# First mixture-of-experts layer of a two-layer decoder: every row through every expert, against 35 tiles of routed rows

**Profiler page.** The page is one execution under the profiler, slowest core; times in us unless marked ns, Lnnn a source line. Parts: engine busy times, 40 slices in busy tenths (PEclk is TensorE's granted clock), DMA queues, the critical chain, the costliest instruction groups (busy, mean ns, idle before and its releaser), DMA issues. The chain is left out here.

```text
span 1578.6 us, 43229 instructions
## 1 busy us (share of the span) xinstructions
PE 1439.2 (91%) x16097; PEld 1109.6 (70%) x16097; DVE 1027.8 (65%) x1711; ACT 835.2 (53%) x1319; POOL 668.8 (42%) x735
## 2 busy tenths in 40 slices
PE   7888998889999987779999999999999999986884
PEld 4445666678998846447777777777777777766774
DVE  4334555578778649567777777777777777738562
ACT  5553332332232237536666666666666666656671
POOL 2300000378778636553344334443444334413763
PEclk9979999999999999979999999999999999998997
DMA  3064996131110010175655566556655565422212
GB/s 83 23 177 130 253 235 145 41 112 64 43 66 23 15 34 2 41 171 135 158 130 129 131 156 141 128 127 148 156 123 128 138 156 134 110 65 82 58 48 87
DMA packets 65765, 170.76 MB, mean 108 GB/s; under 512 B 15072, under 2 KB 37206, under 8 KB 65680
## 3 DMA queue, kind: packets, MB, share of 16 engines
q1 hardware_dynamic: 60688, 154.13, 39.7%
q10 hardware_dynamic: 2688, 11.78, 2.8%
q0 software_dynamic: 2304, 3.68, 0.8%
HBM read 87.73 MB, written 6.32 MB: 60 GB/s over the span
## 5 line engine op out<-in xcount | busy, mean ns | idle before, releaser
L2015 DVE TENSOR_REDUCE hat_tops<-banks 128x1 f32<-128x500 f32 x672 | 439.3, 676 | 153.9 <-PE banks L1760 153.1
L1888 ACT ACTIVATE hat_pb<-banks 125x896 f32<-125x896 f32 x384 | 340.2, 916 | 221.3 <-PE banks L1779 216.3
L1760 PE MATMUL banks<-hat_kh,hat_qm 128*128 128x500 f32 x672 | 299.1, 464 | 4.3 <-DVE hat_tops L2015 3.3
L1779 PEld LDWEIGHTS banks<-hat_q,hat_k 128*125 128x125 f32 x1536 | 219.8, 189 | 74.1 <-ACT hat_pb L1888 31.8
L1779 PE MATMUL banks<-hat_q,hat_k 128*125 128x224 f32 x1536 | 250.7, 286 | 15.5 <-ACT hat_pb L1888 9.1
L1957 POOL CAST hat_kh<-hat_kf 128x500 fp32r<-128x500 f32 x96 | 58.4, 609 | 399.3 <-ACT hat_kf L1901 384.1
L1770 PE MATMUL banks<-hat_pb,hat_vs 125*27 125x168 f32 (+1 forms) x6144 | 166.9, 261 | 0.1
L1770 PEld LDWEIGHTS banks<-hat_pb,hat_vs 125*27 125x27 f32 (+1 forms) x6144 | 132.0, 98 | 44.0 <-issue 24.3
L1760 PEld LDWEIGHTS banks<-hat_kh,hat_qm 128*128 128x128 f32 x672 | 128.4, 193 | 43.5 <-DVE hat_tops L2015 28.9
L1325 ACT ACTIVATE ffn_rg<-banks 128x448 f32<-128x448 f32 x128 | 69.7, 545 | 162.8 <-PE banks L1258 162.7
L1963 POOL TENSOR_TENSOR hat_kl<-hat_kf,hat_kh 128x500 fp32r<-128x500 f32 x96 | 119.5, 1272 | 1.4 <-DMA hat_k<-hat_kh 1.4
(11 more groups left out here) (357 smaller groups left out, 2697.1 us busy)
## 6 DMA issues: line engine op xcount, KB each, us to landing
hat_k<-hat_kh SPq DMA_DIRECT2D x256, 187.5 KB, 4.7
hat_ct<-ctxT SPq DMA_DIRECT2D x32, 750.0 KB, 6.2
hat_k<-hat_kl SPq DMA_DIRECT2D x128, 187.5 KB, 4.5
ctx_cx<-ctx SPq DMA_DIRECT2D x32, 672.0 KB
ctx_cd<-ctxT ACTq DMA_DIRECT2D x15, 750.0 KB, 6.9
ffn_cb<-expert_weights SPq DMA_DIRECT2D x8, 896.0 KB, 4.1
moe_raw<-Mw SPq DMA_DIRECT2D x18, 256.0 KB, 3.5
ctx_cx<-ctx SPq DMA_DIRECT2D x32, 78.0 KB
```

Of the source, the lines that this page charges most:

```text
L1760: peak_out.inc(nc.tensor.matmul(g.bank(PK + m % 2)[:, 0:SB], qm[u][:].rearrange("p h i -> p (h i)")[:, r * 128:r * 128 + 128], kh[u][:, c ...
L1779: mm = nc.tensor.matmul(g.bank(2 * (t % 2) + j // 2)[0:SW, (j % 2) * QW:(j % 2 + 1) * QW], k3[u][:, j, t * SW:(t + 1) * SW], q3[u][:, j, : ...
L1888: exped.inc(nc.scalar.activation(pb[t % 6][:].rearrange("p (n i) -> p n i", n=2), g.ps[0:SW, 2 * (t % 2):2 * (t % 2) + 2, 0:2 * QW], ACT.E ...
L2015: peaked.inc(v.tensor_reduce(tops[:, r, n:n + 1], g.bank(PK + m % 2)[:, 0:SB], AX_X, ALU.max))
```

**Old kernel.**

- time, median of 3: 1590.21 us (1580.11 to 1596.01)
- the profiled execution's own time: 1580.43 us
- its span: 1578.6 us
- TensorE matmul busy in it: 1439.2 us (91%)
- VectorE / ScalarE / GpSimd busy: 1027.8 / 835.2 / 668.8 us
- mean granted TensorE clock: 0.967

**Reference program.**

```python
x = x + L0_attn(layernorm(x))
x = x + L0_xattn(layernorm(x), ctx)
x = x + L0_ffn(layernorm(x))          # <- this one
x = x + L1_attn(layernorm(x))
x = x + L1_xattn(layernorm(x), ctx)
x = x + L1_ffn(layernorm(x))

def L0_ffn(xt):                       # xt [1792, 128]
    scores = softmax(einsum('td,ed->te', xt, Wr))
    k_scores, k_ids = top_k(scores, 2)
    k_w = k_scores / (k_scores.sum(-1, keepdims=True) + eps)
    combine = sum(one_hot(k_ids, 8) * k_w[..., None], axis=1)
    g = einsum('td,efd->etf', xt, Wg)  # 8 experts, 512 wide
    u = einsum('td,efd->etf', xt, Wu)
    h = relu(g) * u
    out_e = einsum('etf,edf->etd', h, Wd)
    return einsum('te,etd->td', combine, out_e)
```

**Change tried.**

`experts_relu` and its helper go. `experts0` now stores the normalised rows, works out a list of places (class `Dispatch`, which the last layer already had; it is moved up unchanged except for the buffer in the first line of the diff), and walks 35 tiles of 128 rows, each belonging to one expert: an expert's rows are padded to a multiple of 128. All 24 weight matrices are loaded and split in two ahead of the tiles and stay on chip. TensorE reads a tile's expert from a small table into a register and addresses the weights with it. A tile's output rows go back by an indirect DMA to a table in memory, and at the end two rows of it for each row of the stream are joined by matmuls with diagonal matrices of the two shares. In `Dispatch`, the methods that do the listing are `on_pe_tally`, `on_pe_places`, `lay_out`, `on_pe_list` and `name`; `bases`, which is new, rounds each expert's count up to whole tiles in some twelve small VectorE operations. The transposed product changes sides: rows are now the stationary operand of the up matmuls, and the hidden tile is transposed before the down matmuls.

```diff
+        self.lanes, self.lane_row = g.spare[:, 1, :].bitcast(BF16).rearrange("p (n i) -> p n i", i=128), sb("lane_row", [128, 128], BF16)
...
-        self.lanes, self.lane_row = sb("lanes", [128, 2 * TT, 128], BF16), sb("lane_row", [128, 128], BF16)
...
+def experts0(g):
...
+    TILES, RAWS, SPLIT, OUTS, AHEAD = 2 * TT + E - 1, 6, 6, 4, 8
+    SETS = 3 * E
+    DVE_FIRST, DVE_LAST = (8, 9, 10), (20, 21, 22, 23)
+    BY_POOL = [k for k in range(SETS) if k not in DVE_FIRST + DVE_LAST]
+    BY_DVE = DVE_FIRST + DVE_LAST
+    GROUPS = [(0, 4), (4, 8), (8, 12), (12, 14)]
...
+        up_high, up_low, down_both = (sb(n, [128, E * 2 * F], F32R) for n in ("up_high", "up_low", "down_both"))
+        raw = [sb(f"raw{u}", [128, F]) for u in range(RAWS)]
+        rows = sb("rows", [128, TILES, D])
+        back = [[rows[:, k * TT + a:k * TT + b, :] for k in range(2)] for a, b in GROUPS]
+        pick = Dispatch(g, ctx, "top0", g.w["FWrT"][:], TILES)
...
+                for k in range(SETS):
+                    e, m = divmod(k, 3)
+                    if k >= RAWS:
+                        sp.wait_ge(*w_low_of(k - RAWS))
+                    source = g.d[("FWgT", "FWuT", "FWdT")[m]][e]
+                    sp.dma_start(raw_part(k), source if m < 2 else source.rearrange("(f p) d -> p f d", p=128)).then_inc(raw_in[k % RAWS], 16)
+                    if k == 12:
+                        for i, (a, b) in enumerate(GROUPS):
+                            sp.wait_ge(rows_kept, i + 1)
+                            sp.dma_start(g.rows[a * 128:b * 128].rearrange("(t p) d -> p t d", p=128), rows[:, a:b, :]).then_inc(rows_stored, 16)
+                sp.wait_ge(rows_stored, 16 * len(GROUPS))
+                for u in range(OUTS):
+                    sp.wait_ge(out_sent[u], 16 * ((TILES - u + OUTS - 1) // OUTS))
+                for i, (a, b) in enumerate(GROUPS):
+                    for k in range(2):
+                        source = g.token_rows0[k * NT + a * 128:k * NT + b * 128].rearrange("(t p) d -> p t d", p=128)
+                        sp.dma_start(back[i][k], source).then_inc(back_in[i], 16)
             @block.gpsimd
             def _(pool):
...
+                nc.gpsimd.memset(rows[:], 0.0).then_inc(cleared, 1)
+                def subtract(k):
+                    pool.wait_ge(*w_high_of(k))
+                    nc.gpsimd.tensor_tensor(low_part(k), raw_part(k), high_part(k).bitcast(F32), ALU.subtract).then_inc(w_low_pool, 1)
+                for k in range(SPLIT):
+                    pool.wait_ge(raw_in[k % RAWS], 16)
+                    pool.sem_inc(rounding, 1)
+                    nc.gpsimd.tensor_copy(high_part(k), raw_part(k)).then_inc(w_high_pool, 1)
+                    subtract(k)
+                for k in BY_POOL[SPLIT:]:
+                    subtract(k)
+                def fetch(t):
+                    nc.gpsimd.indirect_dma_start(out=rows[:, t, :], out_offset=None, in_=g.rows, in_offset=bass.IndirectOffsetOnAxis(ap=pick.fetch_id[:, t:t + 1], axis=0),
+                                                 bounds_check=NT - 1, oob_is_err=False).then_inc(rows_in[t], 16)
+                def send(t):
+                    pool.wait_ge(out_kept, t + 1)
+                    nc.gpsimd.indirect_dma_start(out=g.token_rows0, out_offset=bass.IndirectOffsetOnAxis(ap=pick.send_id[:, t:t + 1], axis=0),
+                                                 in_=ow[t % OUTS][:], in_offset=None, bounds_check=2 * NT - 1, oob_is_err=False).then_inc(out_sent[t % OUTS], 16)
+                pool.wait_ge(rows_stored, 16 * len(GROUPS))
+                pool.wait_ge(pick.named, 2)
+                for t in range(AHEAD):
+                    fetch(t)
+                for t in range(TILES):
+                    if t + AHEAD < TILES:
+                        fetch(t + AHEAD)
+                    send(t)
             @block.tensor
             def _(pe):
...
+                norm.on_pe(pe, lambda c: pick.on_pe_logits(g.bank(4), (0, 3, 7, 10)[c], (3, 7, 10, TT)[c]))
+                for i, (a, b) in enumerate(GROUPS):
+                    if i == 3:
+                        pe.wait_ge(rows_kept, 1)
+                    for t in range(a, b):
+                        mm = nc.tensor.transpose(g.bank(i % 3)[:, (t - a) * D:(t - a + 1) * D], g.xn[:, t * 128:t * 128 + 128], c_["ident"])
+                    mm.then_inc(rows_out, 1)
+                pe.wait_ge(norm.logged, CH)
+                pe.wait_ge(rows_kept, len(GROUPS))
+                pick.on_pe_tally(pe, g.bank(3))
+                pick.on_pe_places(pe, g.bank(2))
+                pick.on_pe_list(pe, g.bank(3))
+                pe.wait_ge(pick.named, 2)
+                pe.wait_ge(dealt, 1)
+                def weights_of(t):
+                    return pe.value_load(expert[0:1, t:t + 1], min_val=0, max_val=(E - 1) * 2 * F)
+                def turn(t):
+                    pe.wait_ge(rows_in[t], 16)
+                    if t:
+                        pe.wait_ge(x_low, t)
+                    nc.tensor.transpose(g.bank(6)[:, 0:128], rows[:, t, :], c_["ident"]).then_inc(turned, 1)
+                def up_part(t):
+                    at = weights_of(t)
+                    pe.wait_ge(x_low, t + 1)
+                    if t >= 2:
+                        pe.wait_ge(made, t - 1)
+                    for n in range(2):
+                        out = g.bank(2 * (t % 2) + n)
+                        wide = bass.ds(at + n * F, F)
+                        nc.tensor.matmul(out, xh[t % 2][:], up_high[:, wide], start=True, stop=False, skip_group_check=True)
+                        nc.tensor.matmul(out, xl[t % 2][:], up_high[:, wide], start=False, stop=False, skip_group_check=True)
+                        mm = nc.tensor.matmul(out, xh[t % 2][:], up_low[:, wide], start=False, stop=True, skip_group_check=True)
+                    mm.then_inc(up, 1)
+                def turn_h(t):
+                    pe.wait_ge(made, t + 1)
+                    if t >= 2:
+                        pe.wait_ge(low, t - 1)
+                    for f in range(FT):
+                        mm = nc.tensor.transpose(g.bank(4 + t % 2)[:, f128(f)], hf[t % 2][:, f128(f)], c_["ident"])
+                    mm.then_inc(h_out, 1)
+                def down_part(t):
+                    at = weights_of(t)
+                    pe.wait_ge(high, t + 1)
+                    pe.wait_ge(low, t + 1)
+                    if t:
+                        pe.wait_ge(out_kept, t)
+                    for f in range(FT):
+                        nc.tensor.matmul(g.bank(7)[:, 0:256], hh[t % 2][:, f128(f)], down_both[:, bass.ds(at + f * 256, 256)], start=(f == 0), stop=False, skip_group_check=True)
+                        mm = nc.tensor.matmul(g.bank(7)[:, 0:128], hl[t % 2][:, f128(f)], down_both[:, bass.ds(at + f * 256, 128)], start=False, stop=(f == FT - 1), skip_group_check=True)
+                    mm.then_inc(down, 1)
+                turn(0)
+                pe.wait_ge(w_low_pool, len(BY_POOL))
+                pe.wait_ge(w_low_dve, len(BY_DVE))
+                for t in range(TILES):
+                    if t + 1 < TILES:
+                        turn(t + 1)
+                    up_part(t)
+                    if t >= 1:
+                        turn_h(t - 1)
+                    if t >= 2:
+                        down_part(t - 2)
+                turn_h(TILES - 1)
+                down_part(TILES - 2)
+                down_part(TILES - 1)
+                pe.wait_ge(lots_made, 2)
+                pe.wait_ge(made, TILES)
+                for i, (a, b) in enumerate(GROUPS):
+                    pe.wait_ge(back_in[i], 32)
+                    for t in range(a, b):
+                        for k in range(2):
+                            mm = nc.tensor.matmul(g.bank(i)[:, (t - a) * 128:(t - a + 1) * 128], back[i][k][:, t - a, :], lots[k][:, t, :],
+                                                  start=(k == 0), stop=(k == 1))
+                    mm.then_inc(joined, 1)
...
+                pick.on_act_exp(act)
+                act.wait_ge(cleared, 1)
+                for i, (a, b) in enumerate(GROUPS):
+                    act.wait_ge(rows_out, i + 1)
+                    nc.scalar.copy(rows[:, a:b, :], g.bank(i % 3)[:, 0:(b - a) * D].rearrange("p (t d) -> p t d", d=D)).then_inc(rows_kept, 1)
+                def cast(k):
+                    act.wait_ge(raw_in[k % RAWS], 16 * (k // RAWS + 1))
+                    nc.scalar.copy(high_part(k), raw_part(k)).then_inc(w_high_act, 1)
+                for k in range(SPLIT, 11):
+                    cast(k)
+                pick.on_act_tally(act, g.bank(3))
+                for k in range(11, 14):
+                    cast(k)
+                pick.on_act_marks(act)
+                for k in range(14, SETS):
+                    cast(k)
+                def keep_high(t):
+                    act.wait_ge(turned, t + 1)
+                    if t >= 2:
+                        act.wait_ge(up, t - 1)
```

(155 more changed lines are left out.)

306 lines of the change are left out of this document (103 added, 203 removed).

**After the run.** Faster: a run takes 5.4% less time than it did.

The changed kernel took 1501.06 us (median of 4 runs, 1495.87 to 1504.68) against 1585.53 us for the kernel before (median of 4 runs): 84.5 us less, ratio 0.9457 with a 95% interval of 0.9394 to 0.952. The forecast was 1528 us.

The account below looks back on a forecast made before the run. TensorE was taken to bound the changed stage: 48 us front + 130 loop + 20 tail = 198 against 259, about 60 less, so 1588 becomes 1528 us. Range 1496 to 1560 in 8 of 10 cases.

Parts of the forecast that it names:

- TensorE is the limit, and a tile costs it 2.8 us: Changed stage's tile loop: TensorE bounds it; up 1.45 us, down 0.8, transposes 0.55, so 2.8 us a tile.
- Two register loads a tile stop TensorE's queue, 0.8 us a tile with the clock's ramp: Tile loop: an allowance of 0.8 us a tile, backed by no row, within 35 x 3.7 = 130 us.
- The first tile 48 us after the start: Front of the changed stage: listing, first fetch and weight splits run serially, putting the first tile at 48 us.
- The tail takes 20 us: Last down matmul to stage end: a send, its landing, the reload and a 9.4 us join, about 20 us.
- GpSimd's fetch and send, 2.6 us, just under TensorE: Tile loop: GpSimd issues a fetch and a send per tile, 1.3 us each, 2.6 us, just under TensorE.
- The two ends of the subtraction: Changed stage: 198 us against 259 before, about 60 us less, taken from 1588 to give 1528 us.
- The way to the other side: Tile loop: register loads drain TensorE's queue, 5.6 us a tile, loop 196, time about 1594; slower by over 1%: 0.03.

**Why the forecast had the limit right and the gain too small.**

The forecast was 60 us less, and 84.5 us were measured. The time fell within the range given, at its lower end, and that is in part luck: of the terms for the changed stage one was 23.8 us too high and another 5.6 us too low.

**Main cause of the outcome: TensorE's work in the layer.** The kernel before sent every row through all eight experts, 1152 matmuls 0.21 us apart, 247 us with hardly a gap. The changed kernel computes 35 tiles at 2.83 us, 99 us, and TensorE was without a gap in its steady part too; with start and end its loop took 106.2 us, 141 us less. The serial parts ahead of the loop and behind it gave 60 us of that back: they grew from 13.7 to 73.5 us. So the layer became 81.2 us shorter, 260.9 to 179.7 us; the rest of the program did not change beyond its own spread.

That TensorE sets the loop's pace was shown in two ways. Seven tiles computed a second time, with nothing to fetch or send, made the loop 19.2 us longer, 2.83 us a tile, so GpSimd does not set it. And with the register loads and two of the six up matmuls of each tile left out, a tile fell to 2.36 us, by just the 0.47 us of those two matmuls, so no chain through ScalarE and VectorE sets it either.

**"TensorE is the limit, and a tile costs it 2.8 us": right.** Measured 2.83 us. In one tile the parts were 1.48 for up (1.45 forecast), 0.96 for down (0.8) and about 0.4 for transposes (0.55).

**"Two register loads a tile stop TensorE's queue, 0.8 us a tile with the clock's ramp": the step that failed.** It was an allowance that no row carried. It made the loop 130 us where 106.2 were measured, 23.8 us too long, which is more than the whole 18.3 us by which the stage was missed. (3.5 us of it are a slip in the sum: it multiplies 35 by 3.7 us, and 2.8 and 0.8 are 3.6.) With the weights taken from fixed places and no loads at all, so that some tiles used another expert's weights, a tile still took 2.83 us and the kernel 1500.64 us. A load is not cheap, though: with eight of them a tile it took 6.7 us, 0.65 us for each one added. The two of this kernel lie in TensorE's sequencer, the part that reads its instructions and hands matmuls to the array's queue. It ran ahead of the array as long as matmuls were queued. The loads showed only where the queue was empty: without them the first up matmul came 0.8 us earlier, and the first tiles took 0.9 us less. They were hidden by a hair: with two matmuls fewer a tile, and the loads left in, a tile still took 2.82 us, and it needed both cuts to reach 2.36. I had added a cost of the sequencer to the array's time in full, when the two ran side by side and the longer one counted. The half clock at the loop's start cost another 2 us or so (the first eleven up matmuls came 0.43 instead of 0.23 us apart).

**"The first tile 48 us after the start": 5.6 us too little.** More than half of it is a collision that I had not looked for. VectorE made the 28 lane matrices of the list in 10.95 us, while in the last expert layer of the kernel before they took 4.64. In the first 8.0 us of it GpSimd was splitting weights, and VectorE got about 11 of the 28 done; once GpSimd had stopped, it did the other 17 in 3.0 us. With GpSimd's last six splits moved to VectorE, behind the list, the 28 took 4.63 us, the first fetch was issued 6.3 us earlier and the first tile started 3.4 us earlier. Where the other 2.2 us come from is not shown.

**"The tail takes 20 us": right.** 19.9 us: the last half copied and sent, its landing, the reload, and a join of 8.2 us. What the seven extra tiles showed besides is that 9 of these 20 us are sends and reloads that nothing covers.

**"GpSimd's fetch and send, 2.6 us, just under TensorE": right, and it was no limit.** They take 2.65 us a tile together. When TensorE was made faster than that, at 2.36 us a tile, GpSimd held it up only after some 25 tiles, since eight tiles are fetched ahead and four outputs can wait to be sent.

**The two ends of the subtraction** were slightly off. The forecast starts from 1588 us, where the median on its page was 1590.21 and is 1585.53 now. Its 259 us for the old stage end at the last matmul, while its 198 us for the new one end at the next stage; on that footing the old stage is 260.9.

**The way to the other side**, a register load that waits for TensorE's queue to drain and a tile of 5.6 us, did not occur: no wait of this kind is in the loop. Eight loads a tile do bring about a tile longer than that, 6.7 us and 1632.22 us for the kernel, but by the sequencer's own time and not by a drained queue.

**What to carry to other kernels.**

Price what an engine's sequencer does (register loads, address arithmetic) against the work queued on the same engine, and take the longer of the two, not the sum; then ask how close they are, because the next cut of the array's work may win nothing. When routing replaces dense work, write down the front before the first tile and the tail behind the last as terms of their own: here they are 53.6 and 19.9 us of 179.7, and TensorE is idle for more than half of the two together, while it has no idle time in the steady loop. Before putting VectorE and GpSimd side by side on operations that read on-chip memory, allow for one holding up the other: here it made 4.63 us into 10.95.

**What the runs showed of the hardware.**

**GpSimd's subtractions held VectorE up.** Stretches of the changed kernel, cut at the end of GpSimd's splits (331.4 us):

```profile
328.00:331.40 3.40, 0.51 (x7) 0.34 (x7) 3.40 (x4) 1.85 (x3) 3.40 (x3) 0.50 0.70 223
331.40:334.40 3.00, 1.18 (x14) 0.84 (x14) 3.00 (x20) 0.62 (x1) 0.01 (x1) 0.50 0.00 1
```

VectorE counts as busy in both, but it finished 4 operations in 3.4 us beside GpSimd's float32 subtractions and 20 in the 3.0 us behind them. Small operations show it too: one of 128x112, otherwise 0.27 us long, took 1.26 us at 307.28, when GpSimd had begun a split at 307.14. GpSimd's own splits did not get longer: 1.27 us each here, and 1.27 us for the first ones of the layer. A busy share does not tell this; the mean length of one lane matrix does (468 ns here, 248 in the last expert layer). DMA traffic is not the cause: beside 287 GB/s of it and an idle GpSimd, operations of 128x112 took 0.27 us. The Trainium skill, page "SBUF — State Buffer", section "Who interferes with whom", says that VectorE and GpSimd share one pair of ports, taken for a whole instruction by whichever comes first, and that the other blocks; VectorE's modes with two ports, and its operations with two inputs in on-chip memory beside a GpSimd operation that reads it, are named as taking part. The rows agree: with six GpSimd splits moved out of their way, the 28 went back from 10.95 to 4.63 us.

**A register load takes about 0.65 us of TensorE's sequencer**, with its range test: three more ahead of the first up matmul lengthened the idle time there from 0.54 to 2.50 us. It is free while the array has enough queued: two loads in a tile of 2.83 us did not show.

**The clock followed TensorE's idleness.** It was 0.50 from 310 to 340 us, when TensorE was busy for 6 of 30 us, and 1.00 between 350 and 440 us; it had computed without a gap from 342.65 us until the clock rose. With eight loads a tile and a gap in each it averaged 0.74 over 20 us of the loop, in which TensorE was busy for 14 us.
